# Writing out the 32 attention tiles on TensorE, ScalarE and VectorE in place of loops

### What is the reference?

```python
AA = jnp.sum(q * q, axis=-1)
qk = jnp.einsum('bid,bjd->bij', q, k)
sim = -(AA[:, :, None] + AA[:, None, :] - 2.0 * qk) * scale
attn = jax.nn.softmax(sim, axis=-1)
out = jnp.einsum('bij,bjd->bid', attn, v)
```

### What was edited?

All 32 tiles are written out by a Python loop on TensorE, ScalarE and VectorE, where 26 (30 on ScalarE) ran inside a loop of the engine. Every tile number is now known as the program is written, so each count that is waited for is a constant. The direct waits of the attention go through the helper `wait`, which issues nothing for a constant count of zero or less. GpSimd's and SyncE's tiles were written out before. The operations and their order on each engine stay.

```diff
 (TensorE)
-            attend(0, 0, start=True)
-            attend(1, 1)
-            attend(2, 0)
-            with pe.Fori(0, (TILES - 6) // 2, 1) as k:
-                attend(2 * k + 3, 1)
-                attend(2 * k + 4, 0)
-            attend(TILES - 3, 1)
-            attend(TILES - 2, 0, ahead=1)
-            attend(TILES - 1, 1, ahead=0)
+            for tile in range(TILES):
+                attend(tile, tile % 2, start=(tile == 0), ahead=min(2, TILES - 1 - tile))
...
 (ScalarE)
-            attend(0, start=True)
-            attend(1)
-            with act.Fori(0, TILES - 2, 1) as k:
-                attend(k + 2)
+            for tile in range(TILES):
+                attend(tile, start=(tile == 0))
...
 (VectorE)
-                        dve.wait_ge(max_ready, taken)
+                        wait(dve, max_ready, taken)
                         if c == 0 and s == 0:
-                            dve.wait_ge(max_turned, ahead)
+                            wait(dve, max_turned, ahead)
                         else:
-                            dve.wait_ge(max_read, taken - 2)
+                            wait(dve, max_read, taken - 2)
...
-            attend(0, 0, start=True)
-            attend(0, 1)
-            attend(1, 0)
-            with dve.Fori(0, (TILES - 6) // 2, 1) as k:
-                attend(k + 1, 1)
-                attend(k + 2, 0)
-            attend(TILES // 2 - 2, 1)
-            attend(TILES // 2 - 1, 0, ahead=1)
-            attend(TILES // 2 - 1, 1, ahead=0)
+            for tile in range(TILES):
+                attend(tile // 2, tile % 2, start=(tile == 0), ahead=min(2, TILES - 1 - tile))
...
```

More of the change, by code:

```diff
@@ L533, in _ @@
             load_q(0, 0, 0)
-            sp.wait_ge(k_ext_set, 3)
+            wait(sp, k_ext_set, 3)
             for c in range(NCH):
@@ L540, in load_r @@
                 slot = tile % 2
-                sp.wait_ge(r_copied, tile + 1)
+                wait(sp, r_copied, tile + 1)
                 for h in range(2):
@@ L547, in store @@
             def store(tile):
-                sp.wait_ge(normalised, tile + 1)
+                wait(sp, normalised, tile + 1)
                 sp.dma_start(o_s[tile, :, :], out_norm[:, tile % 2, :]).then_inc(out_stored[tile % 2], 16)
-            sp.wait_ge(q_ext_set, 3)
+            wait(sp, q_ext_set, 3)
             load_r(0)
@@ L555, in _ @@
                 slot = tile % 2
-                sp.wait_ge(scores_ready, JT * tile + 1)
+                wait(sp, scores_ready, JT * tile + 1)
                 if tile + 2 < TILES:
@@ L565, in _ @@
                     for c in range(NCH):
-                        sp.wait_ge(max_read, taken_through(tile + 1, c, 3, 1))
+                        wait(sp, max_read, taken_through(tile + 1, c, 3, 1))
                         load_k_max(pair + 1, c)
@@ L571, in _ @@
                             load_r(tile + 1)
-                        sp.wait_ge(scores_ready, JT * tile + 4 * (c + 1))
-                        sp.wait_ge(probs_used, JT * tile + 4 * (c + 1))
+                        wait(sp, scores_ready, JT * tile + 4 * (c + 1))
+                        wait(sp, probs_used, JT * tile + 4 * (c + 1))
                         load_k_and_v(pair + 1, c)
@@ L579, in _ @@
             for s in range(2):
-                sp.wait_ge(out_stored[s], 16 * TILES // 2)
+                wait(sp, out_stored[s], 16 * TILES // 2)
         @block.tensor
         def _(pe):
-            pe.wait_ge(consts_loaded, 16)
-            pe.wait_ge(ones_set, 1)
+            wait(pe, consts_loaded, 16)
+            wait(pe, ones_set, 1)
             def maximum(slot, c, s, h, out):
@@ L597, in bank_free @@
                     if not start:
-                        pe.wait_ge(den_copied, tile)
+                        wait(pe, den_copied, tile)
                 elif before == TURN_USE:
-                    pe.wait_ge(r_copied, tile + 2)
+                    wait(pe, r_copied, tile + 2)
                 else:
@@ L608, in maximum_pair @@
                     if c == 0:
-                        pe.wait_ge(qm_loaded[slot], 16 * QM_DMAS * (ahead // 2 + 1))
-                    pe.wait_ge(km_loaded[c], 16 * KM_DMAS * (ahead // NCH + 1))
+                        wait(pe, qm_loaded[slot], 16 * QM_DMAS * (ahead // 2 + 1))
+                    wait(pe, km_loaded[c], 16 * KM_DMAS * (ahead // NCH + 1))
                 for h in range(2):
@@ L616, in turn_maxima @@
             def turn_maxima(tile, chunk_ahead=True):
-                pe.wait_ge(r_ready, tile + 1)
+                wait(pe, r_ready, tile + 1)
                 if chunk_ahead:
@@ L624, in score @@
                 if term == 0 and not (start and jt < 2):
-                    pe.wait_ge(probs_ready, JT * tile + jt - 1)
+                    wait(pe, probs_ready, JT * tile + jt - 1)
                 if term == 3 and jt == 0:
-                    pe.wait_ge(r_loaded[slot], 32 * (tile // 2 + 1))
+                    wait(pe, r_loaded[slot], 32 * (tile // 2 + 1))
                 keys = slice(jt * P, (jt + 1) * P)
@@ L638, in times_v @@
             def times_v(tile, jt):
-                pe.wait_ge(probs_ready, JT * tile + jt + 1)
+                wait(pe, probs_ready, JT * tile + jt + 1)
                 for h in range(2):
@@ L645, in denominators @@
             def denominators(tile, last_tile=False):
-                pe.wait_ge(den_summed, tile + 1)
+                wait(pe, den_summed, tile + 1)
                 if not last_tile:
@@ L654, in attend @@
             def attend(tile, slot, start=False, ahead=2):
-                pe.wait_ge(qab_loaded[slot], 16 * QAB_DMAS * (tile // 2 + 1))
+                wait(pe, qab_loaded[slot], 16 * QAB_DMAS * (tile // 2 + 1))
                 for step in range(STEPS):
-                    pe.wait_ge(kab_loaded[step], 16 * KAB_DMAS * (tile // NCH + 1))
+                    wait(pe, kab_loaded[step], 16 * KAB_DMAS * (tile // NCH + 1))
                     chunk = (step + 1) % NCH
@@ L674, in attend @@
                     if step == 1 and not start:
-                        pe.wait_ge(out_copied, tile)
+                        wait(pe, out_copied, tile)
                     if step >= 1:
@@ L680, in attend @@
                         denominators(tile - 1, last_tile=(ahead == 0))
-            pe.wait_ge(qm_loaded[0], 16 * QM_DMAS)
+            wait(pe, qm_loaded[0], 16 * QM_DMAS)
             for c in range(NCH):
-                pe.wait_ge(km_loaded[c], 16 * KM_DMAS)
+                wait(pe, km_loaded[c], 16 * KM_DMAS)
                 for s in range(4):
@@ L688, in _ @@
                     if i >= 2:
-                        pe.wait_ge(first_read, 2 * (i - 1))
+                        wait(pe, first_read, 2 * (i - 1))
                     for h in range(2):
                         maximum(0, c, s, h, scores[:, i % 2, h, :]).then_inc(first_ready, 1)
-            pe.wait_ge(qm_loaded[1], 16 * QM_DMAS)
+            wait(pe, qm_loaded[1], 16 * QM_DMAS)
             for s in range(4):
@@ L699, in _ @@
                     maximum(1, 0, s, h, ring[:, use_of(0, s, h) % RING, :]).then_inc(max_ready, 1)
-            attend(0, 0, start=True)
-            attend(1, 1)
-            attend(2, 0)
-            with pe.Fori(0, (TILES - 6) // 2, 1) as k:
-                attend(2 * k + 3, 1)
-                attend(2 * k + 4, 0)
-            attend(TILES - 3, 1)
-            attend(TILES - 2, 0, ahead=1)
-            attend(TILES - 1, 1, ahead=0)
+            for tile in range(TILES):
+                attend(tile, tile % 2, start=(tile == 0), ahead=min(2, TILES - 1 - tile))
             for jt in range(JT - STEP, JT):
                 times_v(TILES - 1, jt)
-            pe.wait_ge(den_copied, TILES - 1)
+            wait(pe, den_copied, TILES - 1)
             denominators(TILES - 1, last_tile=True)
@@ L716, in exponentials @@
             def exponentials(tile, jt, start):
-                act.wait_ge(scores_ready, JT * tile + jt + 1)
+                wait(act, scores_ready, JT * tile + jt + 1)
                 if not (start and jt < PSLOTS):
-                    act.wait_ge(probs_used, JT * tile + jt - PSLOTS + 1)
+                    wait(act, probs_used, JT * tile + jt - PSLOTS + 1)
                     before = tile if jt >= PSLOTS else tile - 1
@@ L723, in exponentials @@
                     if j in POOL_JTS:
-                        act.wait_ge(pool_added, POOL_OPS * before + pool_ops_through(j))
+                        wait(act, pool_added, POOL_OPS * before + pool_ops_through(j))
                     else:
-                        act.wait_ge(dma_added, 16 * (len(DMA_JTS) * before + DMA_JTS.index(j) + 1))
+                        wait(act, dma_added, 16 * (len(DMA_JTS) * before + DMA_JTS.index(j) + 1))
                 nc.scalar.activation(probs[:, jt % PSLOTS, :, :], scores[:, jt % 2, :, :], ACT.Exp,
@@ L730, in copy_out @@
             def copy_out(tile, first=False):
-                act.wait_ge(probs_used, JT * (tile + 1))
```

(49 more changed lines are left out.)

### What did one profiled run look like?

How to read it: one execution, slowest core, us unless ns; L and a number is a source line. 1 busy time by engine, 2 the same in 40 slices (tenths; PEclk the granted TensorE clock), 3 DMA queues, 4 the chain that set the end, 5 groups by cost and what they waited for, 6 DMA issues and landing times. The chain is left out here.

```text
span 2936.6 us, 50822 instructions
## 1 busy us (share of the span) xinstructions
PE 2796.1 (95%) x16420; PEld 1553.3 (53%) x16420; DVE 1872.1 (64%) x2601; ACT 1248.1 (43%) x1378; POOL 1907.6 (65%) x1085
## 2 busy tenths in 40 slices
PE   4999689999999999999999999999999999999797
PEld 3888445555455555454555454545554545555385
DVE  6332576666676666666666666666666666674267
ACT  2444134444444444444444444444444444444313
POOL 1111257777777777777777777777777777777503
PEclk9999789999999999999999999999999999999898
DMA  5444634444466644444556444445664444444543
GB/s 215 152 155 154 194 81 93 101 101 101 98 125 146 146 100 102 96 101 102 123 137 156 98 101 100 101 96 116 138 167 101 101 97 101 104 95 91 142 168 115
DMA packets 178978, 353.06 MB, mean 120 GB/s; under 512 B 47651, under 2 KB 64609, under 8 KB 177697
## 3 DMA queue, kind: packets, MB, share of 16 engines
q0 software_dynamic: 55296, 201.35, 34.2%
q1 hardware_dynamic: 123424, 148.31, 15.7%
HBM read 89.03 MB, written 59.11 MB: 50 GB/s over the span
## 5 line engine op out<-in xcount | busy, mean ns | idle before, releaser
L767 DVE SCALAR_TENSOR_TENSOR p_run_max<-p_ring,p_aa_col,p_run_max 128x512 f32<-128x512 f32 x1922 | 1316.9, 747 | 683.6 <-PE p_ring L590 674.6
L727 ACT ACTIVATE p_probs<-p_scores 128x1024 f32<-128x1024 f32 x1024 | 1050.2, 1027 | 1229.5 <-PE p_scores L633 1170.1
L886 POOL TENSOR_TENSOR p_den_pool<-p_den_pool,p_probs 128x1024 f32<-128x1024 f32 x576 | 1446.6, 2511 | 167.8 <-ACT p_probs L727 135.5
L641 PE MATMUL p_out<-p_probs,p_v 128*64 128x512 f32 x4096 | 935.5, 599 | 0.0
L633 PE MATMUL p_scores<-p_q_hl,p_k_hl 64*128 64x512 f32 x6144 | 921.3, 401 | 9.8 <-issue 6.7
L633 PEld LDWEIGHTS p_scores<-p_q_hl,p_k_hl 64*128 64x128 f32 x6144 | 560.4, 185 | 303.5 <-issue 219.7
L641 PEld LDWEIGHTS p_out<-p_probs,p_v 128*64 128x64 f32 x4096 | 271.3, 136 | 503.7 <-issue 498.0
L590 PE MATMUL p_ring<-p_q_max,p_k_max 64*128 64x512 f32 x1984 | 472.6, 469 | 29.1 <-DVE p_run_max L767 13.2
L895 POOL DMA_DIRECT2D p_den_dma<-p_probs x352 | 308.9, 878 | 257.6 <-DMA p_den_dma<-p_probs 203.5
L633 PE MATMUL p_scores<-p_q_ext,p_k_ext 64*128 64x512 f32 x2048 | 408.0, 390 | 0.0
L590 PEld LDWEIGHTS p_ring<-p_q_max,p_k_max 64*128 64x128 f32 x1984 | 192.3, 184 | 303.7 <-DVE p_run_max L767 253.9
(11 more groups left out here) (115 smaller groups left out, 1538.6 us busy)
## 6 DMA issues: line engine op xcount, KB each, us to landing
p_den_dma<-p_probs POOLq DMA_DIRECT2D x384, 512.0 KB, 4.5
q_scratch<-p_qk_st SPq DMA_DIRECT2D x32, 512.0 KB, 2.8
k_scratch<-p_qk_st SPq DMA_DIRECT2D x32, 512.0 KB, 2.8
p_q_hl<-q_scratch SPq DMA_DIRECT2D x32, 512.0 KB, 4.9
p_k_hl<-k_scratch SPq DMA_DIRECT2D x32, 512.0 KB
p_x<-x_in SPq DMA_DIRECT2D x8, 1024.0 KB, 12.2
v_scratch<-p_v_and_sq SPq DMA_DIRECT2D x32, 256.0 KB, 2.3
p_q_max<-q_scratch SPq DMA_DIRECT2D x32, 256.0 KB, 3.6
```

The lines of the kernel that those rows point to most:

```text
L641: last = nc.tensor.matmul(out_ps[h * D:(h + 1) * D, :], v_sb[:, jt, h * D:(h + 1) * D], probs[:, jt % PSLOTS, h, :], start=(jt == 0), stop ...
L727: nc.scalar.activation(probs[:, jt % PSLOTS, :, :], scores[:, jt % 2, :, :], ACT.Exp, scale=0.25).then_inc(probs_ready, 1)
L767: return nc.vector.scalar_tensor_tensor(out=run_max[:, h, :], in0=scored, scalar=own, in1=run_max[:, h, :], op0=ALU.add, op1=ALU.max)
L886: nc.gpsimd.tensor_tensor(den_pool[:, slot, :, :], before, probs[:, jt % PSLOTS, :, :], ALU.add).then_inc(pool_added, 1)
```

### What were the times without the change?

| | |
|---|---|
| median of 3 runs | 2940.29 us (2940.21 to 2947.28) |
| the profiled execution's own time | 2938.41 us |
| its span in the profile | 2936.6 us |
| TensorE busy | 2796.1 us, 95% of the span |
| TensorE weight loads | 1553.3 us, 53% |
| VectorE busy | 1872.1 us, 64% |
| ScalarE busy | 1248.1 us, 43% |
| GpSimd busy | 1907.6 us, 65% |
| instructions in the profile | 50822 |

### What was predicted before the run?

TensorE was taken to set the attention's pace. 26 tiles at 74.9 us make 1947.4 us against 1936.6 us, 11 us more, so 2940.3 us becomes about 2951 us; range 2946 to 2960 us.

### Did it help?

Run time stayed within half a per cent, up by 0.4%.

The kernel after takes 2951.91 us, the median of 8 runs (2950.86 to 2954.32), against 2939.53 us for the kernel before in runs beside it (2937.63 to 2947.28). The ratio is 1.004, with a 95% interval of 1.0029 to 1.0051: slower, by about 12 us.

What follows compares the result with a forecast made beforehand.

Steps and rivals of the forecast that it cites:

- The sum: Attention's 26 looped tiles: written out at 74.9 us each, 1947.4 us against 1936.6 us, 11 us more.
- The cause of the slower tile: VectorE's eight maxima a step take 5.61 against 5.44 us; TensorE waits for them, about 1.4 us a tile over eight steps.
- Constants as such: Attention tiles written out, with constant waits, were claimed about 1.5 us slower all through than looped tiles without a turn.
- The turn of the loop: End of every second looped attention tile: the change removes about 2 us there, 13 times.
- The strongest way to the other side: Slow written-out tiles belong to loop neighbourhood or stage ends; only 13 turns of 2 us go: about 2914 us; faster 0.11.
- Stalls where a new pair of heads is loaded: Possible waits in attention at loads of new heads; allowed for by the range's upper end, 2960 us, without their own size.
- ScalarE: ScalarE has slack in the attention, so writing out its loop should not matter; no time was given.

### Why the size was right and the mechanism wrong

The main cause of the slowdown is on TensorE, in the order of two waits. A pair of maxima matmuls waits for two banks that VectorE frees one after the other. Written out with constant counts, the wait that ends last stands in an instruction of its own ahead of the pair, and the pair's first weight load starts 104 ns after VectorE frees the bank; inside the old loop the matmul carries that wait itself, and the load starts after 43 ns. With these two waits swapped in the source and nothing else changed, the handover is 42 ns and the kernel takes 2900.55 us in place of 2951.91 us. The late start comes about 24 times a tile (607 times in the 25.3 tiles between 600 and 2500 us), in a circle in which VectorE waits for TensorE's products and TensorE for VectorE's reads, and a tile takes 74.97 us where a looped one without a turn took 73.39 us. Over 26 tiles that is 41.1 us lost. Against it stand the 13 turns of the loop that went away: a tile with a turn took 75.58 us on average, so they gave back (75.58 - 73.39) x 13 = 28.5 us. The net is 12.6 us; the kernel went from 2939.53 to 2951.91 us, 12.4 us more.

- **The sum.** The prediction priced a tile written out at 74.9 us, from the four such tiles that the kernel before already held, and a looped one at 74.49 us with its share of the turns. It came to 11 us more and about 2951 us. Measured: 74.97 us a tile and 2951.91 us. These are measured lengths and hold whatever makes a written-out tile slow, so the hit says nothing for the cause that the prediction gave.
- **The cause of the slower tile: the step that failed.** The prediction put it down to VectorE, whose eight maxima of a step took 5.61 us in place of 5.44 us, and had TensorE wait for that. It was the other way round: TensorE refilled the ring late, and VectorE waited. Three handovers a step at 61 ns more make the 0.17 us that the prediction saw in the burst. The loop put back on VectorE alone left the kernel at 2951.32 us with 5.61 us for the eight maxima. The order of TensorE's two waits swapped, with VectorE's program untouched, gave 5.44 us and 2900.55 us. In a circle of two engines the longer burst does not tell which of the two is late; here the handovers told it, 43 against 104 ns on TensorE's side and the same 0.75 us for VectorE's operation.
- **Constants as such.** The prediction tied the slow pace to constant waits. They are only half of it: constants leave two waits ahead of one matmul, and the order in which they were written put the one that ends last into an instruction of its own. With the order swapped the waits are still constants and a tile takes 73.28 us, even less than in the loop.
- **The turn of the loop.** The prediction took about 2 us for a turn. It is 2.2 us on average, and TensorE's: with the loop back on TensorE alone the kernel took 2937.29 us, and a tile with a turn about 75.5 us; with the loop on VectorE alone no tile showed it.
- **The strongest way to the other side.** The prediction named about 2914 us, if the slow pace belonged to the ends of the stage. It did not: with everything written out all tiles from 3 to 28 took 75.0 us. But its ground, that only the turns go, describes the kernel with the waits swapped, at 2900.55 us: lower, in part because tiles 1, 2, 29 and 30, written out before as well, became 1.6 to 1.8 us shorter each.
- **Stalls where a new pair of heads is loaded**, allowed for at the upper end, did not come: no tile from 3 to 28 took over 75.01 us.
- **ScalarE.** The prediction expected its loop not to matter. No run put that loop back alone; but tile 2, the first that ScalarE looped over while TensorE and VectorE were written out, took 75.00 us before and 74.97 us after.

The Trainium skill's page "Perfetto Trace Analysis", section "Identifying Dependency Chains", says that extra wait instructions may be put ahead of an instruction that waits for several engines. The trace shows such instructions ahead of the pairs, recorded with 51 ns each, though here both waits were for one engine.

What is not settled is a remainder: the 61 ns of one handover, 24 times a tile, make 1.46 us, while a tile lost 1.58 us; the 0.12 us between them were not followed.

### What carries over to other kernels?

Where one instruction needs two waits, look at which of them ends last and see that the instruction itself carries it; the other, met one operation of VectorE earlier, stood in front at no cost that showed here. A loop written out removes its turns, but it also changes where the waits stand, so compare the same handover in both forms before counting on the gain; here the order of two waits turned 12 us lost into 39 us won. And where the kernel already holds some tiles in the new form, their measured length is a better forecast than any account of why.

### What did the runs show of the hardware?

A wait in an instruction of its own on TensorE delayed the weight load that followed by 62 ns against a wait that the load carries: 104 against 42 ns after the release, with TensorE written out either way.

The turns of TensorE's loop over two tiles cost 28.5 us in the kernel before, 2.2 us each on average over 13. Twelve of them jump back, and such a jump is recorded on TensorE with 3.3 to 3.9 us; the thirteenth, which leaves the loop, with 0.08 us. Most of a jump lies beside matmuls that run meanwhile: with TensorE's loop alone one jump lasts from 1938.93 to 1942.61 us, and the matmuls before it run until 1942.46 us. What is left are two idle stretches, in this turn, one of the dearer, 0.61 us at the first scores and 2.37 us some 5 us later, ahead of the second pair of maxima; that tile took 76.32 us where one without a turn took 73.27 us.

The profile pages show a queue of kind "instruction" that moves more with TensorE's loop than without it; the kernel with TensorE's loop alone first, then the kernel after:

```profile
q8 instruction: 158, 2.59, 0.4%
```

```profile
q8 instruction: 126, 2.06, 0.3%
```

In that loop's trace a packet of 16 KB on this queue starts at 1945.36 us, where the 2.37 us of idle time begin at 1945.44 us, and at each of the 12 jumps one starts between 1.4 us before and 0.2 us after that second stretch begins. This points to code that is loaded after the jump; no run tests it.

The Trainium skill's page "Advanced Engine Details and Errata", section "Control Flow Timing", gives about 51 ns for a branch and 108 ns for a compare and branch. The two together would be 0.16 us a turn, an estimate from that page; the jumps back on TensorE are recorded with more than 3 us, and the measurement decides. On VectorE, which sits idle for some 3.6 us between two bursts, a jump back is recorded with 0.06 us, and its loop cost nothing that shows: 2951.32 us with it against 2951.91 us.
